# Zero products while the weights load, a new load order and new engine orders in a one-core vision-transformer tower

## Chip, core and metric

One core of one Trainium2 chip. Times are device microseconds of one execution; lower is better. Before: 213.36 us, the median of three runs.

## What is computed

Sixteen images of 3 x 112 x 112 pixels (49 patches of 768 values each) go through one block, in float32:

```
h = LN(W_tok LN(patches) + b)                                  # 768 -> 192 features
h = h + LN(q + Wo softmax(content + position scores) V + bo)   # q = LN(h), 12 heads, relative positions
h = h + F(LN(h))   # attention 2 (12 heads, plain), then an MLP 192 -> 768 -> 192 with exact GELU
```

For the first half of the images F uses all heads and channels; for the second half it is a sum of three masked copies (12, 6 and 4 heads; 192, 96 and 64 channels) with given weights.

## The kernel before

Two images (2 x 49 rows, padded to 2 x 64 partitions) make a lane, two lanes (w = 0, 1) make a step, four steps (n or m = 0 to 3) make the run. The steps of the second half of the images ("small") come first. Nothing is planned at run time: each engine has a list of calls written out by hand, runs it strictly in order, and waits on semaphores inside the calls. So a call that waits holds up everything behind it on its engine, and the lists are what this change is mostly about.

The stages of a step, with the functions and the line that the profile gives them:

- Loads on SP's queue. For each lane xT (patches transposed, for PE, two buffers xT_even and xT_odd) and x (patches as rows, for the moments, one buffer). refill_x and refill_xT wait until the buffer was read. Weights go out in the order written.
- Setup on PE: weight_mean and embedding_shift (gain_product, L1642, six calls of 192 columns each, and each call is two instructions in the trace as float32 products are), fold on DVE, then positions (L1657, from rk and post), position_weights (L1669, from wqt), content_weights (L1680).
- Embedding: first_embed and embed_part (L1428; a step's lane is cut into three thirds of two calls each), front_embed on ACT (L702), moments of the patches (first_patch on DVE in step 0, front_squares on ACT after it, L708), patch_rsqrt on POOL, embed_moments on DVE.
- Front: rsqrt on POOL (L438, L439), first_h and first_query on DVE in step 0, front_h and front_query on POOL after it (L462 to L465, L471), front_queries (transposes on PE, a copy on ACT or DVE).
- Position scores: front_scores on PE (L1483), raw_scores (a copy by ACT L720 or DVE L1084), store_scores and load_scores on SP: the scores go to DRAM and come back skewed (posS, four loads a lane, L330).
- Attention 1: values (L1497), content_queries (L1514), content_scores (L1528), softmax_front on DVE (L1041, L1051, L1056), exp_scores on ACT (L687), transposes (L1379), transposed_probs, attend (L1393, L1398), attended on DVE (L1104, L1105), input_sum, project_first (L1412), sum_moments, sum_centred, hidden (L1025).
- Attention 2: twice_normalised (L1011), turn_norm, n1_columns, projections, second_values, second_scores, softmax_front again, project_second, second_sum.
- MLP: mlp_input (L1011), mlp_turn, n2_columns, then nine (small) or three pairs of fc1 (L1611), gelu on ACT, fc2 (L1629), and result.

POOL also makes the additions query_bias, hidden_shift, hidden_bias, once_normalised and remainder, and sum_gumbel (L520 to L522); ACT makes small_biases, small_projection and kept_weights once. stay_busy(w, bank, count) makes PE multiply a weight tile by itself count times (128 columns, L1638) into a bank that nobody reads.

## Time and profile before

| | us |
|---|---|
| median of 3 runs (212.26 to 213.74) | 213.36 |
| the profiled execution | 213.15 |
| its span, first to last instruction | 211.4 |
| PE busy in it | 192.7 |
| fillers (L1638) among that, 126 instructions | 18.6 |

The rows further down come from that one execution and count from its span's start. A timeline row is: start, length, engine, line, operation, operands, count, and in brackets the idle time of the engine before it with what ended it.

### The profile page before, as it was taken

The page shows a single profiled execution, that of the slowest core. Times are in us where ns is not written, and L with a number is a line of the kernel's source. Part 1 is how long each engine was busy: PE and PEld are TensorE (multiplying, and loading weights), DVE is VectorE, ACT ScalarE, POOL GpSimd, SP SyncE. Part 2 cuts the span into 40 slices and gives each one's busy share as a digit, 9 for nine tenths or more (in the row PEclk, how much of TensorE's full clock was granted, in tenths as well). Part 3 has the DMA queues.
Part 4 walks back from the last instruction along what each step waited for, and adds up shares of the span by engine and source line. Part 5 has one row for each costly group of instructions (what it writes and reads, how often), then busy time and mean ns, then how long its engine had stood idle before and what let it go on. Part 6 is the DMA issues. An engine that isn't in the chain of part 4 may idle for free.

```text
span 211.4 us, 6601 instructions
## 1 busy us (share of the span) xinstructions
PE 192.7 (91%) x2742; PEld 163.7 (77%) x2742; DVE 130.4 (62%) x300; ACT 101.4 (48%) x223; POOL 92.8 (44%) x189
## 2 busy tenths in 40 slices
PE   0999989938999899899989999999998999989994
PEld 0999769926778678678866977977788888879893
DVE  1287130486983779995549878766759874774301
ACT  6201441359635552574646475457763524652230
POOL 4036000689999986038994012692011076401300
PEclk9999999996999999999999999999999999999999
DMA  5898088994456000145000004610000000100101
GB/s 210 300 242 272 22 282 215 305 301 188 130 198 171 3 3 3 63 170 141 0 3 3 0 3 180 194 40 3 3 0 3 3 2 0 40 3 0 37 3 37
DMA packets 8512, 19.96 MB, mean 94 GB/s; under 512 B 1649, under 2 KB 3586, under 8 KB 8482
## 3 DMA queue, kind: packets, MB, share of 16 engines
q1 hardware_dynamic: 7794, 19.16, 28.4%
q8 instruction: 22, 0.36, 0.7%
q10 hardware_dynamic: 688, 0.38, 0.6%
q14 instruction: 8, 0.07, 0.1%
HBM read 14.81 MB, written 4.72 MB: 92 GB/s over the span
## 4 chain that ended last, share of the span: by engine, by line
PE 36%; DVE 8%; POOL 3%; issue 2%; ACT 1%; DVEq 0%; POOLq 0%
PE ps L1629 10%; PE ps L1611 8%; PE ps L1412 3%; PE ps L1545 3%; PE ps L1393 2%; DVE inv L1104 2%; PE ps L1558 2%; PE ps L1398 1%; DVE top L1051 1%; PE ps L1379 1%; PE ps L1514 1%; POOL h L462 1%; PE ps L1405 1%; PE ps L1364 1%; PE ps L1572 1%
## 5 line engine op out<-in xcount | busy, mean ns | idle before, releaser
L438 POOL TENSOR_TENSOR var_eps<-mv,norm_eps 128x1 f32<-128x1 f32 x34 | 7.4, 218 | 59.2 <-DVE mv L998 59.1
L793 ACT ACTIVATE hid<-ps,col 128x196 f32<-128x196 f32 x48 | 17.8, 423 | 25.8 <-PE ps L1611 25.7
L1611 PE MATMUL ps<-n2T,w 96*128 96x196 f32 (+2 forms) x120 | 25.4, 341 | 0.3 <-ACT n2T L694 0.3
L1104 DVE RECIPROCAL inv<-ps 96x196 f32<-96x196 f32 x16 | 22.0, 1372 | 4.8 <-PE ps L1398 4.6
L1611 PEld LDWEIGHTS ps<-n2T,w 96*128 96x128 f32 (+2 forms) x120 | 19.2, 186 | 3.4 <-issue 2.1
L439 POOL TENSOR_TENSOR rstd<-var_eps,minus_half 128x1 f32<-128x1 f32 x34 | 19.5, 572 | 2.7
L1629 PE MATMUL ps<-w_kept,hid 128*113 128x64 f32 (+2 forms) x144 | 20.3, 287 | 0.0
L1629 PEld LDWEIGHTS ps<-w_kept,hid 128*113 128x113 f32 x144 | 18.3, 178 | 1.3 <-issue 0.7
L687 ACT ACTIVATE prob<-sc 128x588 f32<-128x588 f32 x16 | 11.3, 705 | 16.0 <-DVE sc L1056 9.6
L1638 PE MATMUL ps<-wtok 128*128 128x128 f32 x126 | 18.6, 282 | 0.0
L1638 PEld LDWEIGHTS ps<-wtok 128*128 128x128 f32 x126 | 16.0, 191 | 2.4 <-issue 2.1
L1379 PE MATMUL ps<-ident,prob 113*128 113x113 f32 x96 | 12.9, 271 | 5.1 <-ACT prob L687 5.0
L1379 PEld LDWEIGHTS ps<-ident,prob 113*128 113x128 f32 x96 | 9.6, 143 | 7.3 <-ACT prob L687 6.7
L784 ACT ACT_TABLE_LOAD x11 | 14.1, 1283 | 0.2
L480 POOL TENSOR_TENSOR h_beta<-h,row 128x192 f32<-128x192 f32 x8 | 5.2, 657 | 17.4 <-DMA wo<-w_o_dram 17.4
L1545 PE MATMUL ps<-nT,wqkv 96*96 96x98 f32 x128 | 12.7, 251 | 0.0
L1545 PEld LDWEIGHTS ps<-nT,wqkv 96*96 96x96 f32 x128 | 11.6, 163 | 0.8
L488 POOL TENSOR_TENSOR qn_bo<-qn,row 128x192 f32<-128x192 f32 x8 | 4.7, 592 | 14.9 <-PE ps L1412 14.9
L1514 PE MATMUL ps<-qnT,wqk 49*64 49x196 f32 x96 | 10.3, 335 | 0.4 <-DVE v L1069 0.4
L1393 PEld LDWEIGHTS ps<-probT,v 128*32 128x32 f32 x384 | 6.9, 113 | 4.8 <-issue 4.5
L1393 PE MATMUL ps<-probT,v 128*32 128x49 f32 x384 | 9.1, 214 | 1.0 <-DVE probT L1076 1.0
L1076 DVE COPY probT<-ps 128x339 f32<-128x339 f32 x18 | 8.8, 503 | 1.8 <-PE ps L1379 1.8
(139 smaller groups left out, 418.5 us busy)
## 6 DMA issues: line engine op xcount, KB each, us to landing
raw_scores<-raw SPq DMA_DIRECT2D x8, 480.0 KB, 2.9
posS<-raw_scores SPq DMA_DIRECT2D x32, 116.1 KB, 2.9
xt<-x_dram SPq DMA_DIRECT2D x8, 384.0 KB, 7.4
xT_even<-x_t_dram SPq DMA_DIRECT2D x4, 384.0 KB, 6.8
xT_odd<-x_t_dram SPq DMA_DIRECT2D x4, 384.0 KB, 11.8
w<-w_fc_dram SPq DMA_DIRECT2D x2, 576.0 KB, 10.9
out_dram<-res SPq DMA_DIRECT2D x8, 96.0 KB, 1.7
wtok<-w_tok_dram SPq DMA_DIRECT2D x1, 576.0 KB, 4.0
```

Source lines behind the costliest of these rows:

```text
L439: pool.tensor_tensor(rstd[w][:, i, 0:1], var_eps[w][:, i, 0:1], minus_half[:, 0:1], ALU.pow).then_inc(done, 1)
L687: act.activation(dst, src, ACT.Exp).then_inc(prob_ready[a][w], 1)
L784: act.activation(table_out[:, tables[0]:tables[0] + 1], zero[:], function)
L793: last = act.activation(blocks(hid_all[:, j, i, :]), ps[w][:, bank, i * BOTH:(i + 1) * BOTH].rearrange("p (x t) -> p x t", t=TOK), ACT.Gel ...
L1104: link(dve.reciprocal(inv[w][:], ps[w][0:DC, B, 4 * TOK:8 * TOK]))
L1379: last = pe.transpose(ps[w][:, m // 3, (m % 3) * P:(m % 3) * P + ROWS], prob[w][0:ROWS, m, :, :].rearrange("p r t -> p (r t)"), ident[0:RO ...
L1393: pe.matmul(ps[w][part, B, first:first + TOK], vals[:, b, m, :], probT[w][:, m, b * ROW:b * ROW + TOK], start=True, stop=True)
L1514: last = pe.matmul(ps[Q_LANES[i]][r * ROW:(r + 1) * ROW, C, (m % 2) * BOTH:(m % 2 + 1) * BOTH], wqk[half, m, :], blocks(qnT_all[half, m // ...
L1545: last = pe.matmul(ps[w][0:DC, bank, c * 2 * TOK:(c + 1) * 2 * TOK], cols, tokens(nT, w, kc), start=(kc == 0), stop=(kc == 1))
L1611: last = pe.matmul(dst, w1[a:b, kc, cols], blocks(n2T_all[a:b, kc, :]), start=(opened and k == 0 and not (small and i > 0)), stop=(k == le ...
L1629: last = pe.matmul(ps[1][0:ROWS, D3, w * D:w * D + KEEP[v]], hid[w][:, j, i, 0:ROWS], weights[:, c + i, :], start=(j == 0 and i == 0 and w ...
L1638: pe.matmul(ps[w][:, bank, 0:P], wtok[:, 0, 0:P], wtok[:, 0, 0:P], start=True, stop=True)
```

## The change

- A tile of zeros, warm, and one PSUM bank are set by DVE; PE multiplies the tile by itself seven times before it waits for the weights. ACT's second zero fill leaves that bank out.
- Loads: lane 0's patches, then rk and post, then lane 1's patches. The x of step 1 moves up to the place of the xT of step 2, which moves behind the skewed score loads. Later refills go lane 1 first.
- positions moves between the two first_embed calls; content_scores(0) ahead of embed_part(1).
- Choices of engine: mlp_input on POOL for five of eight (both lanes of steps 0 and 1, lane 1 of step 2); n2_columns on DVE for four of eight; transposed_probs 21 on ACT (14 before) and 11 on DVE; raw_scores 14 on ACT (11 before); values 7 on ACT (10 before). ACT's values write only the half of the partitions that isn't zero, and POOL zeroes v1 and v2 once.
- New orders on all engines. The code and PE's list up to embed_part(3) as a diff:

```diff
-            for w in lanes:
-                load_xT(0, w)
-            for w in lanes:
-                load_x(0, w)
+            load_xT(0, 0)
+            load_x(0, 0)
             for dst, src in ((rk, r_kernel), (post, pos_t)):
                 sp.dma_start(dst[:], src).then_inc(keys_loaded, 16)
+            load_xT(0, 1)
+            load_x(0, 1)
             sp.dma_start(wqt[:], w_qt).then_inc(rel_loaded, 16)
...
             for w in lanes:
-                refill_xT(2, w)
+                refill_x(1, w)
             store_scores(0, 0)
             store_scores(0, 1)
             load_scores(0, 0)
             load_scores(0, 1)
+            refill_xT(2, 0)
+            refill_xT(2, 1)
             load_late()
-            refill_x(1, 0)
-            refill_x(1, 1)
             load_attention()
             load_network()
+            refill_xT(3, 1)
             refill_xT(3, 0)
...
+                for vals in (v1, v2):
+                    pool.memset(vals[w][:], 0.0)
...
+            def normalised(n, w, i, src, dst, twice=0):
+                pool.wait_ge(rstd_ready(i)[w], norm_count(n, i))
+                return pool.tensor_scalar(dst, src, mv[w][:, i, 0:1], rstd[w][:, i, twice:twice + 1],
+                                          ALU.subtract, ALU.mult)
...
+            def mlp_input(n, w):
+                if n > 0:
+                    pool.wait_ge(n2T_mm[w], n)
+                normalised(n, w, 5, f2[w][:], nr2[w][:]).then_inc(nr2_ready[w], 1)
...
-                act.activation(ps[w][:].rearrange("p b c -> p (b c)"), zero[:].to_broadcast([P, 4 * 512]),
+                banks = (4, 3)[w]
+                act.activation(ps[w][:, 0:banks, :].rearrange("p b c -> p (b c)"), zero[:].to_broadcast([P, banks * 512]),
                                ACT.Copy).then_inc(zeroed_a, 1)
...
+                    rows_r = slice(r * ROW, (r + 1) * ROW)
                     last = act.activation(
-                        dst[:].rearrange("p b m (r d) -> p (b m) r d", r=2)[:, :, r, :],
-                        ps[w][:, C, 0:D].rearrange("p (x d) -> p x d", d=DV), ACT.Copy, scale=half[:, r:r + 1])
+                        dst[rows_r].rearrange("p b m (r d) -> p (b m) r d", r=2)[:, :, r, :],
+                        ps[w][rows_r, C, 0:D].rearrange("p (x d) -> p x d", d=DV), ACT.Copy)
...
+            dve.memset(warm[:], 0.0)
+            dve.memset(ps[1][:, D3, :], 0.0).then_inc(warm_ready, 1)
...
+            def n2_columns(n, w):
+                size = "s" if is_small(n) else "l"
+                dve.wait_ge(n2T_mm[w], n + 1)
+                affine_columns(w, D3, n2T, c2(f"n2{size}_g"), c2(f"n2{size}_b")).then_inc(n2T_ready[w], 1)
...
+            pe.wait_ge(warm_ready, 1)
+            for _ in range(7):
+                pe.matmul(ps[1][:, D3, 0:P], warm[:], warm[:], start=True, stop=True)
             pe.wait_ge(zeroed_a, 1)
             pe.wait_ge(tok_loaded, TOK_LOADED)
             pe.wait_ge(wtok_c_ready, 1)
             weight_mean()
             embedding_shift()
             first_embed(0)
+            positions()
             first_embed(1)
-            stay_busy(0, C, 4)
-            positions()
-            stay_busy(0, C, 3)
             position_weights()
+            content_weights()
             front_queries(0, 0, FRONT)
-            content_weights()
+            stay_busy(1, D3, 1)
+            front_scores(0, 0)
+            stay_busy(0, D3, 7)
             front_queries(0, 1, FRONT)
-            front_scores(0, 0)
-            stay_busy(0, D3, 5)
+            stay_busy(0, D3, 1)
             front_scores(0, 1)
             stay_busy(0, D3, 2)
             values(0, 0)
             content_queries(0, 1)
             content_queries(0, 2)
             stay_busy(0, D3, 2)
+            content_scores(0, 0)
+            content_scores(0, 1)
             embed_part(1, 0, 0)
-            embed_part(1, 0, 1)
-            embed_part(1, 0, 2)
             embed_part(1, 1, 0)
             embed_part(1, 1, 1)
             embed_part(1, 1, 2)
-            content_scores(0, 0)
-            content_scores(0, 1)
-            embed_part(2, 1, 0)
+            embed_part(1, 0, 1)
+            embed_part(1, 0, 2)
+            transposes(0, 0, 0)
             embed_part(2, 0, 0)
             embed_part(2, 0, 1)
+            embed_part(2, 1, 0)
+            embed_part(2, 1, 1)
+            transposes(0, 1, 0)
             embed_part(2, 0, 2)
-            embed_part(2, 1, 1)
             embed_part(2, 1, 2)
-            stay_busy(0, D3, 7)
-            transposes(0, 0, 0)
+            attend(0, 1, 0)
+            attend(0, 0, 0)
+            input_sum(0, 1)
+            input_sum(0, 0)
+            project_first(0, 1)
+            stay_busy(0, D3, 3)
+            project_first(0, 0)
+            stay_busy(0, D3, 19)
+            front_queries(1, 1, C)
+            front_queries(1, 0, C)
             stay_busy(0, D3, 1)
-            transposes(0, 1, 0)
-            attend(0, 0, 0)
-            input_sum(0, 0)
-            input_sum(0, 1)
-            attend(0, 1, 0)
-            stay_busy(0, D3, 1)
-            project_first(0, 0)
-            front_queries(1, 0, C)
-            front_queries(1, 1, C)
-            stay_busy(0, D3, 1)
-            project_first(0, 1)
             front_scores(1, 0)
-            stay_busy(0, D3, 5)
+            stay_busy(0, D3, 4)
+            turn_norm(0, 0)
             front_scores(1, 1)
-            stay_busy(0, D3, 1)
+            projections(0, 0)
             embed_part(3, 0, 0)
             embed_part(3, 0, 1)
             embed_part(3, 0, 2)
-            turn_norm(0, 0)
             embed_part(3, 1, 0)
             embed_part(3, 1, 1)
             second_values(0, 0)
```

PE's list then goes: second_scores(0,0), projections(0,1), second_values(0,1), values(1,0), transposes(0,0,1), second_scores(0,1), content_queries(1,0), attend(0,0,1), content_queries(1,2), values(1,1), transposes(0,1,1), project_second(0,0), content_queries(1,1), attend(0,1,1), content_scores(1,0), front_queries(2,0), one filler, project_second(0,1), three, mlp_turn(0,0), three, transposes(1,0,0), content_scores(1,1), front_queries(2,1), input_sum(1,0), attend(1,0,0), mlp_turn(0,1), front_scores(2,0), transposes(1,1,0), project_first(1,0), fc1(0,0), input_sum(1,1), front_scores(2,1). Before, both of these stood ahead of fc1(0,0).

The new lists of the others where the prediction follows them:

```
ACT   front_embed(0,0) rel_out front_embed(0,1) wrel_out wqk_out raw_scores(0) x4 queries_out(0) x3
      load_table(Exp) exp(0,0) front_embed(1,1) front_embed(1,0) front_squares(1,1) front_squares(1,0)
      transposed_probs(0,0) exp(0,1) transposed_probs x2 small_biases front_embed(2,0) small_projection
DVE   fold first_patch(0) embedding_bias embed_moments(0,0) first_patch(1) first_h(0) embed_moments(0,1)
      first_query(0) front_queries(0,0) first_h(1) first_query(1) front_queries(0,1) values(0) x2
      softmax_front(0,0) softmax_front(0,1) embed_moments(1,1) embed_moments(1,0) transposed_probs(0,1)
      attended(0,1) attended(0,0) sum_moments(0,1) front_moments(1,1) sum_centred(0,1) sum_moments(0,0)
      front_moments(1,0) sum_centred(0,0) hidden(0,0) front_queries(1,1) front_queries(1,0)
      twice_normalised(0,0) n1_columns(0,0) hidden(0,1)
POOL  patch_rsqrt(1,1) patch_rsqrt(1,0) rsqrt(1,1,1) sum_gumbel rsqrt(1,0,1) query_bias x2 hidden_shift x2
      front_h(1,1) front_h(1,0) rsqrt(1,1,2) rsqrt(0,0,3) rsqrt(1,0,2) front_query(1,1) front_query(1,0)
      query_bias(1,1) hidden_shift(1,0) rsqrt_twice(0,0,4) hidden_bias(0,0) once_normalised(0,0) ...
      rsqrt(2,0,2) front_query(2,0) rsqrt(2,1,2) remainder(0,0) rsqrt(0,0,5) front_query(2,1) mlp_input(0,0)
      rsqrt(3,0,1) rsqrt(0,1,5) remainder(0,1) mlp_input(0,1)
```

## Rows read from the trace of the kernel before

**Rows 1.** The page, busy time of each engine.

```profile
PE 192.7 (91%) x2742; PEld 163.7 (77%) x2742; DVE 130.4 (62%) x300; ACT 101.4 (48%) x223; POOL 92.8 (44%) x189
```

**Rows 2.** Table by stage: stretch, length, busy PE PEld DVE ACT POOL, clock, DMA share.

```profile
43.00:60.00 17.00, 12.36 (x184) 9.35 (x183) 14.08 (x35) 11.44 (x29) 15.43 (x32) 0.90 0.61 210
60.00:92.30 32.30, 31.08 (x574) 25.29 (x574) 25.06 (x54) 15.76 (x37) 21.73 (x41) 1.00 0.20 63
92.30:117.70 25.40, 23.91 (x371) 19.34 (x366) 16.66 (x36) 15.08 (x33) 18.84 (x36) 1.00 0.20 59
117.70:198.00 80.30, 78.41 (x1134) 66.57 (x1127) 57.65 (x115) 41.55 (x92) 24.33 (x50) 1.00 0.10 31
```

**Rows 3.** One line's instructions, L1642: ns shortest/median/longest, first and last start.

```profile
L1642 PE MATMUL ps<-wtok,gain_768th x12: 527/527/660, 5.1 to 8.7; 128*128 128x192 f32 x12
...
L1642 PE MATMUL ps<-wtok,col x12: 326/412/527, 9.1 to 11.8; 128*128 128x192 f32 x12
```

**Rows 4.** Timeline of PE, 5 to 43 us.

```profile
5.09 4.18 PE L1642 MATMUL ps<-wtok,gain_768th 128*128 128x192 f32 x12 [5.09 <-DVE gain_768th L968]
...
11.96 4.10 PE L1428 MATMUL ps<-wtok_c,xT_even 128*128 128x193 f32 x24
...
16.79 2.82 PE L1657 MATMUL ps<-post,rk 96*128 96x97 f32 x24
...
23.22 1.04 PE L1483 MATMUL ps<-wrel,qnT 49*32 49x240 f32 x32
...
31.89 4.17 PE L1428 MATMUL ps<-wtok_c,xT_odd 128*128 128x193 f32 x24
36.00 1.32 PE L1528 MATMUL ps<-qnT,qw 49*49 49x49 f32 x96
...
41.28 1.72 PE L1638 MATMUL ps<-wtok 128*128 128x128 f32 x14
```

**Rows 5.** Timelines of DVE and ACT around the first softmax.

```profile
36.91 0.77 DVE L1041 TENSOR_TENSOR sc<-ps,posS 128x588 f32<-128x588 f32 x1 [5.16 <-PE ps L1528]
...
39.56 0.94 ACT L708 ACTIVATE xt<-xt,emb_mm_odd 128x768 f32<-128x768 f32 x1 [3.12 <-DMA xt<-x_dram]
...
43.77 0.69 ACT L687 ACTIVATE prob<-sc 128x588 f32<-128x588 f32 x1
```

**Rows 6.** Timeline of PE: transposes(0,1,0) and front_scores(1,1).

```profile
48.13 1.06 PE L1379 MATMUL ps<-ident,prob 113*128 113x113 f32 x6 [2.58 <-ACT prob L687]
...
58.07 1.04 PE L1483 MATMUL ps<-wrel,qnT 49*32 49x240 f32 x32
```

**Rows 7.** Table by stage for PE alone: stretch, length, busy, granted clock, DMA.

```profile
49.00:50.00 1.00, 1.00 (x32) 0.50 0.62 241
```

**Rows 8.** Timeline of POOL: sum_gumbel and the front_query pairs of steps 1, 2.

```profile
41.34 0.19 POOL L520 TENSOR_TENSOR gum_sum<-gum,zero 128x1 f32<-128x1 f32 x1
...
52.37 2.00 POOL L471 TENSOR_SCALAR qn<-h,mv,rstd 128x192 f32<-128x192 f32 x2
...
74.46 2.01 POOL L471 TENSOR_SCALAR qn<-h,mv,rstd 128x192 f32<-128x192 f32 x2
```

**Rows 9.** Timeline of PE: fc1(0,0) and content_scores(2,0).

```profile
92.33 0.93 PE L1611 MATMUL ps<-n2T,w 64*128 64x196 f32 x4
...
117.02 0.77 PE L1528 MATMUL ps<-qnT,qw 49*49 49x49 f32 x48
```

**Rows 10.** One line's instructions, L1011 (twice_normalised, mlp_input): ns shortest/median/longest.

```profile
L1011 DVE TENSOR_SCALAR nr<-h,mv,rstd x8: 379/389/636, 60.6 to 176.2; 128x192 f32<-128x192 f32 x8
L1011 DVE TENSOR_SCALAR nr<-f,mv,rstd x8: 350/372/380, 82.1 to 197.3; 128x192 f32<-128x192 f32 x8
```

**Rows 11.** SP's skewed loads; rk's issue, KB and landing; landing of xT_odd.

```profile
28.07 4.45 SPq L330 DMA_DIRECT2D posS<-raw_scores  x8
...
rk<-r_kernel_dram SPq DMA_DIRECT2D x1, 576.0 KB, 10.1
...
DMA to landing us min/median/max: 7.1/11.8/14.6
```

More of the change, by code:

```diff
@@ L1089, in front_queries, with affine_columns @@
                 dve.tensor_copy(qnT[w][:, :, 0:ROWS], turned(ps[w][0:WIDE, bank, 0:2 * P])).then_inc(qnT_ready[w], 1)
+            def affine_columns(w, bank, dst, gain, shift):
+                for c in range(2):
+                    last = dve.tensor_scalar(dst[w][:, c, 0:ROWS], ps[w][0:DC, bank, c * P:c * P + ROWS], gain[:, c:c + 1],
+                                             shift[:, c:c + 1], ALU.mult, ALU.add)
+                return last
             def n1_columns(n, w):
@@ L1770, in _ @@
+            stay_busy(1, D3, 3)
+            transposes(1, 0, 0)
             content_scores(1, 1)
-            mlp_turn(0, 0)
             front_queries(2, 1, C)
-            stay_busy(1, D3, 4)
-            front_scores(2, 0)
-            transposes(1, 0, 0)
-            stay_busy(0, D3, 2)
             input_sum(1, 0)
             attend(1, 0, 0)
+            mlp_turn(0, 1)
+            front_scores(2, 0)
             transposes(1, 1, 0)
+            project_first(1, 0)
+            fc1(0, 0)
@@ L1780, in _ @@
+            input_sum(1, 1)
             front_scores(2, 1)
-            mlp_turn(0, 1)
-            input_sum(1, 1)
-            project_first(1, 0)
             attend(1, 1, 0)
-            fc1(0, 0)
-            stay_busy(1, D3, 5)
-            project_first(1, 1)
             fc1(0, 1)
             fc2(0, 0)
+            project_first(1, 1)
+            fc1(0, 2)
+            turn_norm(1, 0)
             fc2(0, 1)
-            turn_norm(1, 0)
-            fc1(0, 2)
+            projections(1, 0)
@@ L1793, in _ @@
+            fc1(0, 3)
             second_values(1, 0)
-            projections(1, 0)
+            fc2(0, 2)
+            second_scores(1, 0)
+            fc1(0, 4)
             turn_norm(1, 1)
-            fc1(0, 3)
-            second_scores(1, 0)
+            fc2(0, 3)
+            values(2, 0)
             second_values(1, 1)
-            fc2(0, 2)
             projections(1, 1)
-            values(2, 0)
+            content_queries(2, 0)
             transposes(1, 0, 1)
             second_scores(1, 1)
-            content_queries(2, 0)
+            content_queries(2, 2)
@@ L1828, in _ @@
             project_first(2, 0)
+            fc1(0, 7)
+            fc2(0, 6)
+            attend(2, 1, 0)
             input_sum(2, 1)
-            fc1(0, 6)
-            attend(2, 1, 0)
-            fc2(0, 5)
-            fc1(0, 7)
-            project_first(2, 1)
-            fc2(0, 6)
             fc1(0, 8)
             fc2(0, 7)
+            project_first(2, 1)
+            mlp_turn(1, 0)
             turn_norm(2, 0)
             fc2(0, 8)
+            projections(2, 0)
             second_values(2, 0)
-            projections(2, 0)
-            mlp_turn(1, 0)
             mlp_turn(1, 1)
+            stay_busy(0, D3, 2)
+            second_scores(2, 0)
             turn_norm(2, 1)
-            second_scores(2, 0)
-            second_values(2, 1)
+            fc1(1, 0)
             projections(2, 1)
             values(3, 0)
-            fc1(1, 0)
+            second_values(2, 1)
+            transposes(2, 0, 1)
             second_scores(2, 1)
-            transposes(2, 0, 1)
             content_queries(3, 0)
+            attend(2, 0, 1)
             values(3, 1)
-            attend(2, 0, 1)
+            content_queries(3, 2)
             transposes(2, 1, 1)
-            content_queries(3, 2)
+            project_second(2, 0)
             fc1(1, 1)
-            project_second(2, 0)
             attend(2, 1, 1)
-            fc1(1, 2)
             fc2(1, 0)
             content_queries(3, 1)
-            fc1(1, 3)
+            fc1(1, 2)
             project_second(2, 1)
             content_scores(3, 0)
-            fc1(1, 4)
+            fc1(1, 3)
             content_scores(3, 1)
@@ L1869, in _ @@
             fc2(1, 2)
-            fc2(1, 3)
+            stay_busy(0, C, 3)
             transposes(3, 0, 0)
             transposes(3, 1, 0)
-            stay_busy(0, C, 1)
+            input_sum(3, 0)
             attend(3, 0, 0)
-            input_sum(3, 0)
+            input_sum(3, 1)
             attend(3, 1, 0)
+            fc1(1, 4)
+            fc2(1, 3)
+            project_first(3, 0)
             fc1(1, 5)
-            input_sum(3, 1)
-            project_first(3, 0)
+            project_first(3, 1)
             fc2(1, 4)
-            project_first(3, 1)
             fc1(1, 6)
```

384 lines of the change are left out of this document (191 added, 193 removed).

## Prediction

> **What bounds the kernel now.** I read the page's busy line first: PE is busy for 91% of the span, every other engine for 62% or less [rows 1]. The table by stage says where PE is not full: 12.36 of 17.0 us between 43 and 60, but 31.08 of 32.3, 23.91 of 25.4 and 78.41 of 80.3 in the stages after it [rows 2]. So from 60 us on PE is the bound and only work taken off it, or work done earlier, counts; before 60 us the bound is a chain of waits, and there an order can win. PE's part of the timeline, with DVE's and ACT's beside it, shows that chain.
>
> - PE's first two groups run slowly. The clock column of the stages stands at 1.00 there, yet twelve products of 192 columns take 527 ns each, and the later ones of the same form come down to 326 [rows 3]: the durations show the lower of the two levels (1.2 and 2.4 GHz) in a stretch that the column gives as full. The first group takes 4.18 us from 5.09 on, and the embedding starts only at 11.96 [rows 4].
> - The first softmax starts on DVE at 36.91 and had waited 5.16 us for content_scores on PE; on PE these stand at 36.00, right behind 4.17 us of embed_part(1) [rows 4, 5].
> - Its exponential starts on ACT at 43.77, though DVE had finished three instructions of 0.77 us by 39.3: ACT's queue ahead of it holds front_squares, the first of which waited until 39.56 for its patches, and small_biases [rows 5]. So PE stands before the second lane's transposes until 48.13, and then the granted clock is at 0.50 (1.2 GHz) at 49 us [rows 6, 7].
>
> **The change part by part.** The sum is made against the profiled execution: 213.15 us, of which the span is 211.4. It lies 0.21 under the median of 213.36. Times "after" are worked out from the durations of before, step by step, in the new orders.
>
> *Products on zeros.* Two memsets on DVE (the trace has none into PSUM; 512 columns by the 0.77 us for 588 [rows 5] make 0.7, between 0.2 and 1), then seven calls of 128 columns. Twelve cold instructions took 4.18 us [rows 4], which is 0.70 a call of 192 columns, 0.46 in proportion for 128, so 3.3 us: from about 1.8 to 5.1, done as the first real product becomes possible at 5.09. Nothing waits for them. At the high level both real groups would take 24 x 0.17 = 4.1 us where they take 6.9 (5.09 to 11.96): the gain lies between 0 (the zeros don't lift the clock) and 2.8. I take 2.4, since the clock may rise inside the first group. If the zeros overran, each call would cost at most 0.46.
>
> *Loads in another order.* rk lands 10.1 us after its issue, behind 2.1 MB [rows 11]; behind 1.3 MB now, at the same rate, near 10 us instead of 13.3. positions (2.82 us [rows 4]) therefore finds its data when it follows first_embed(0) at 11.7, and hides lane 1's later patches. Seven fillers go. front_scores(0,0) comes out at 19.5 instead of 23.22 [rows 4]: 3.7 earlier. Lane 1, whose patches now land later, gains 2.4. All four score copies on ACT instead of three cost 0.57 more there, in line. The skewed loads of the scores are issued at 25.4 instead of 28.07 [rows 11]. Next patches (x of step 1) ride among the loads, so front_squares no longer waits for DMA; in exchange xT of step 2 is issued behind the eight skewed loads, near 30, and I let it land at 35 to 36, when embed_part(2) wants it.
>
> *content_scores ahead of embed_part(1), exp ahead of the squares.* 36.00 becomes 36.00 - 2.5 (earlier queries) - 4.2 (the embedding moved behind) = 29.3. The scores from DRAM land near 30.3, so they are late next: softmax starts 6.6 earlier. Its exponential follows at once: 32.7 instead of 43.77, 11 earlier. The second lane's softmax follows the first directly; its transposes come at 38.5 instead of 48.13, 9.6 earlier. PE then has no hole of the kind that stands before the slow stretch at 49, which gives back another 1.4 us of half-speed work.
>
> *What takes the lead away: POOL.* Step 1's front cannot follow at that pace. embed_part(1) now ends at 34.7, squares at 36.2 and 37.4, and from 38.3 POOL runs without a gap: sum_gumbel 0.8, two rsqrt 1.7, four bias additions 2.4, two front_h 4.8, three rsqrt 2.4, two front_query 2.0, together 14.1: to 52.4. Before, POOL went from sum_gumbel at 41.34 to the end of front_query at 54.37 [rows 8]. So of 9.6 us only 2.0 are left here. The nineteen fillers (0.25 each by seven in 1.72 [rows 4], 4.5 in all) stand in this wait: they cost nothing as long as POOL is what is late, and 4.5 if not. front_scores(1,1) starts at 55.2 instead of 58.07 [rows 6]: 2.9 earlier.
>
> *What keeps it: the second attention of step 0.* It doesn't need POOL's front of step 1. hidden(0,0) stands on DVE at 49.4, so turn_norm, projections and second_values of lane 0 fill PE between 54 and 61 among embed_part(3), where before embed_part(3) ran alone. Followed through the queues, with POOL still gapless up to mlp_input(0,1) at about 81, fc1(0,0) comes at 85.7 instead of 92.33 [rows 9]: 6.6 earlier, of which 1.3 is PE work (front_scores(2,1), input_sum) that now stands behind it. content_scores(2,0) ends at 111.9, where before it started at 117.02 and took 0.77 [rows 9]: 5.8 earlier, with one fc1 (0.93) and one fc2 group (0.9) more done. In PE's work the lead is 5.3 at the first point and about 7.4 at the second.
>
> *The rest.* From 117.7 to 198 PE is busy for 97.6% [rows 2]; the same products remain, with two fillers more (+0.5). I give this stretch nothing, between -2 (its idle time gone) and +3.
>
> *Changes of engine.* Five mlp_input go to POOL, where the same kind of operation takes about 1.0 us (two front_query in 2.00 [rows 8]) instead of 0.37 on DVE [rows 10]: 0.64 later each, 3.2 if all stood on PE's path. mlp_turn waits for them and everything behind it on PE waits too, but fc1 and fc2 groups stand around it; I take 0 to 0.5. ACT's values keep two instructions with the same columns over half the partitions: between a gain of 0.2 and nothing, nothing taken. The new memsets on POOL run while it is idle anyway, before its first moments; the shorter zero fill isn't waited for. The other moves between ACT and DVE are in the walk.
>
> DVE's normalisation took 379 to 636 ns for one form [rows 10], so meeting POOL stretched it by at most 0.26. The Trainium skill (SBUF — State Buffer, "Who interferes with whom") says that DVE and GpSimd hold a shared port as an exclusive lock for a whole instruction, so that the loser fully blocks. By that rule each added POOL operation could hold DVE for all of its 1.0 us, 5 us for five, and the sum would be 1; by the row it is 1.3 at most, and DVE isn't the bound.
>
> **Sum.** A lead of 5.3 to 7.4, less up to 0.5 for mlp_input and 0.5 for fillers: I take 6.0. 213.15 - 6.0 = 207.2.
>
> **Rivals.**
>
> A. *POOL is the bound up to 90 us.* For: in my walk it has no gap from 38 to 81, and it reaches the end of front_query(2) at 76.6, where before it was there at 76.47 [rows 8]. Against: before, PE used that result only at 81, so POOL had room. If it binds, the lead is what front_scores(1,1) shows: 2.9, 210.3.
>
> B. *The zeros don't lift the clock.* For: nothing in this trace shows such products. Against: PE's clock in rows 3 and 7 follows what PE was doing. Then the 2.4 us come back in front of everything: 209.6.
>
> C. *DVE and POOL block each other.* The 5 us above: 212.2. Against it stands the small stretch of rows 10.
>
> D. *The moved xT of step 2 comes late; slower than before.* The four xT_odd loads took 7.1 to 14.6 us to land [rows 11]. Issued at 30.2 behind the skewed loads and landing after 14.6, it holds embed_part(2,0,0) until 44.8 instead of 35.4, and on PE's queue transposes(0,1,0) and both attend stand behind it. The nineteen fillers still run after them, so front_queries(1,1), 51.2 in my walk, comes at 45.8 + 9.4 + 4.5 = 59.7, and all later work 8.5 late: 215.7. It eats the lead if the load lands after 42.4 (35.4, plus 1 of slack, plus 6). Against: the traffic it would queue behind is 0.9 MB, less than before.
>
> E. *More gain.* The fuller order also removes idle time and fillers after 118: a lead of 9, 204.2.
>
> **How the numbers follow.** Forecast (205 to 209) 0.50, A 0.15, B 0.10, C 0.05, D 0.07, E 0.13. About 1% (2.1 us) is what a measurement here can tell from no change. Faster by over 1%: forecast, B, E and two thirds of A, 0.83; within: C and the rest of A, 0.10; slower: D, 0.07. The range goes from 203.0 to 211.5, leaving out D, C and the far end of E.
>
> **What would show it.** Right: the first group of real products at 326 ns and under 3 us; front_scores(0,0) near 19.5; first softmax near 30 with exp right behind it; no stretch at 0.50; front_scores(1,1) near 55; fc1(0,0) near 86; POOL gapless from 38 to 81. Wrong: first group at 527 ns (B); embed_part(2,0,0) waiting for DMA past 36 (D); PE idle on POOL between 64 and 92 (A); a lead at 92 that is gone by 198, which no step of mine allows for.

## Result and profile after

The changed kernel took 211.64 us (median of 20 executions, 208.89 to 213.71); the kernel before 213.36 beside it. The ratio is 0.987 [0.984, 0.990]: 1.3% faster, some 2.8 us, where 6.0 were forecast. (Ratios leave out disturbed executions, so they aren't the ratios of the medians.) 207.2 was too low and the range (203.0 to 211.5) was missed at its upper end. Executions are sorted by their mean granted clock: one at 1.0 took 209.6, eight at 0.991 to 0.992 had a median of 210.5, eight at 0.984 of 211.9, three at 0.975 to 0.976 of 213.5; the profiled one (212.85, span 211.0) is one of those at 0.984 and 1.2 us above the median, so its rows show less of a lead than the ratio does.

The table by stage of the changed kernel, with the columns of [rows 2]:

```profile
43.00:60.00 17.00, 13.01 (x113) 10.63 (x104) 8.09 (x20) 8.95 (x23) 16.20 (x29) 0.86 0.58 190
60.00:92.30 32.30, 30.63 (x538) 23.71 (x544) 24.35 (x53) 17.99 (x41) 24.44 (x49) 0.97 0.24 77
92.30:117.70 25.40, 24.58 (x395) 19.53 (x387) 17.99 (x40) 12.01 (x27) 17.88 (x33) 1.00 0.19 59
117.70:198.00 80.30, 78.37 (x1168) 66.43 (x1165) 57.93 (x116) 41.17 (x90) 27.07 (x53) 1.00 0.10 31
```

The stage that should have gained, 43 to 60, is the one where PE has least to show: 113 instructions instead of 184, at a clock of 0.86 instead of 0.90. POOL is busy for 16.2 of its 17 us. Behind 60 us the rows are nearly those of before.

PE's part of the timeline, to be held against [rows 4, 6, 9]:

```profile
5.04 3.32 PE L1670 MATMUL ps<-wtok,gain_768th 128*128 128x192 f32 x12
...
10.14 2.13 PE L1456 MATMUL ps<-wtok_c,xT_even 128*128 128x193 f32 x12
13.00 2.92 PE L1685 MATMUL ps<-post,rk 96*128 96x97 f32 x24 [0.73 <-DMA post<-pos_t_dram]
...
20.64 1.03 PE L1511 MATMUL ps<-wrel,qnT 49*32 49x240 f32 x32 [0.25 <-DVE qnT L1114]
...
30.56 1.32 PE L1556 MATMUL ps<-qnT,qw 49*49 49x49 f32 x96
...
39.65 0.74 PE L1407 MATMUL ps<-ident,prob 113*128 113x113 f32 x6
...
47.07 4.41 PE L1666 MATMUL ps<-wtok 128*128 128x128 f32 x38
53.98 0.45 PE L1490 MATMUL ps<-ident,qn 113*113 113x113 f32 x2 [2.50 <-POOL qn L475]
54.97 0.61 PE L1490 MATMUL ps<-ident,qn 113*113 113x113 f32 x2 [0.54 <-POOL qn L475]
...
56.07 1.84 PE L1511 MATMUL ps<-wrel,qnT 49*32 49x240 f32 x32
57.84 2.07 PE L1666 MATMUL ps<-wtok 128*128 128x128 f32 x8
59.71 0.59 PE L1392 MATMUL ps<-ident,nr 113*96 113x113 f32 x2
60.23 1.84 PE L1511 MATMUL ps<-wrel,qnT 49*32 49x240 f32 x32
...
90.78 0.93 PE L1639 MATMUL ps<-n2T,w 64*128 64x196 f32 x4
```

Read it from the top: the first scores come 2.6 us earlier (20.64 for 23.22), content_scores 5.4, the second lane's transposes 8.5 (39.65 for 48.13). Then nineteen fillers, 2.5 us without work, and front_scores(1,1) at 60.23, which is 2.2 *later* than before. From 55.1 to 61.9 every product takes nearly twice its time; the table by the microsecond (columns as above) says why, for the granted clock is at 0.50 there:

```profile
54.00:55.00 1.00, 0.46 (x3) 0.28 (x3) 0.40 (x1) 1.00 (x2) 1.00 (x2) 1.00 0.83 298
55.00:56.00 1.00, 1.00 (x4) 0.74 (x4) 0.38 (x1) 0.98 (x2) 1.00 (x3) 0.56 0.74 203
...
61.00:62.00 1.00, 1.00 (x25) 0.21 (x9) 0.93 (x5) 0.00 (x0) 0.92 (x3) 0.53 0.20 73
62.00:63.00 1.00, 1.00 (x19) 1.00 (x12) 0.93 (x5) 0.82 (x2) 0.86 (x3) 1.00 0.06 23
```

The view of PE's waits between 47 and 91 us (us in total, times, longest) has three lines:

```profile
PE ps L1490 <- POOL qn L475: 3.0, 2, 2.5
PE ps L1407 <- ACT prob L711: 0.9, 2, 0.5
PE ps L1440 <- DVE avT L1137: 0.7, 1, 0.7
```

The first is front_queries(1), which waits for front_query(1) on POOL; the other two lie behind 80 us. So from 54.97 to 80.6 PE has no idle time of even 0.1 us. What front_query(1) stood behind, and two norms of step 0, on POOL and DVE:

```profile
42.03 0.19 POOL L537 TENSOR_TENSOR gum_sum<-gum,zero 128x1 f32<-128x1 f32 x1 [1.05 <-DMA wo<-w_o_dram]
...
46.35 0.18 DVE L1023 BATCH_NORM_AGGREGATE mv<-stats 128x2 f32<-128x6 f32 x1
...
52.10 0.42 DVE L1050 SCALAR_TENSOR_TENSOR h<-yc,rstd,h_beta 128x192 f32<-128x192 f32 x1 [0.78 <-POOL rstd L443]
...
52.92 2.00 POOL L475 TENSOR_SCALAR qn<-h,mv,rstd 128x192 f32<-128x192 f32 x2
...
59.97 0.19 POOL L442 TENSOR_TENSOR var_eps<-mv,norm_eps 128x1 f32<-128x1 f32 x1
```

front_query(1) ends at 54.92 (54.37 before). hidden(0,0), the row at 52.10, waits for rsqrt(0,0,3). And the last row is rsqrt(0,1,3), lane 1 of the *first* attention: its moments are there at 46.5, POOL comes to it at 59.97. Late as these two are, none of PE's waits is for them.

A lead that no single row shows is PE's work left. I count the products that PE's list still has at a row, fillers left out, at their median durations behind 62 us, and ask how much earlier than the kernel before the changed one has as little left (an estimate, good to about 1 us). Profiled executions, at times of the kernel before:

| lead in us at | 52 | 64 | 72 | 90 | 205 |
|---|---|---|---|---|---|
| changed kernel | 7.9 | -1.8 | -0.1 | 0.0 | 0.3 |
| e3_dve | 9.2 | 0.0 | 0.9 | 1.0 | 1.1 |
| e5_embed | 9.3 | 6.4 | 1.1 | 0.8 | 1.1 |
| e6_dve2 | 8.0 | 1.6 | 3.2 | 3.2 | 3.5 |
| e8_mlp | 8.3 | -1.3 | 0.5 | -3.8 | -3.7 |
| e9_all | 10.9 | 8.8 | 2.3 | 0.3 | 0.6 |
| e12_chain | 10.4 | 8.5 | 7.5 | 5.6 | 5.9 |
| e14_hold | 7.3 | 5.4 | 4.4 | 2.0 | 2.3 |

Two things hold in every line. What a kernel leads by at 90 us it leads by at the end, within 0.4. And at 52 each of these leads by 7 or more: the case is decided between 52 and 90. The changed kernel has lost its whole lead by 64.

Executions also differ ahead of all this. With the same calls on PE up to there, front_scores(0,0) starts between 18.63 (e2_late) and 22.15 us (e13_exp): the first group takes 2.2 to 3.6 us, and positions waits up to 1.9 us for post. So the points that matter are better counted from each execution's own first scores (us; the forecast's from its 19.5):

| | first scores at | front_query(1) ends | front_scores(1,1) | fc1(0,0) | last two apart |
|---|---|---|---|---|---|
| forecast | 19.5 | 32.9 | 35.7 | 66.2 | 30.5 |
| before | 23.22 | 31.2 | 34.9 | 69.1 | 34.3 |
| changed kernel | 20.64 | 34.3 | 39.6 | 70.1 | 30.6 |
| e4_cold | 20.65 | 34.2 | 37.6 | 68.0 | 30.5 |
| e5_embed | 19.35 | 34.2 | 37.6 | 70.6 | 33.0 |
| e6_dve2 | 21.92 | 30.7 | 34.3 | 65.6 | 31.3 |
| e10_hold | 18.84 | 34.4 | 39.8 | 70.0 | 30.2 |
| e12_chain | 19.43 | 30.6 | 35.2 | 65.7 | 30.4 |
| e14_hold | 19.89 | 33.3 | 37.9 | 68.8 | 30.9 |

Counted so, the changed kernel has no lead left at fc1(0,0), though some PE work has moved behind it: what these two executions differ by is the earlier first scores.

### The profile page after: what moved, and what is told of

Read it like the earlier page. It is cut to its first block, busy times and chain, and to the rows that moved or that the text cites. A ratio compares the mean times of both kernels' runs of the same rounds, so it can differ in the third digit from the quotient of the medians.

```text
span 211.0 us, 6626 instructions
## 1 busy us (share of the span) xinstructions
PE 195.5 (93%) x2752; PEld 164.4 (78%) x2752; DVE 131.2 (62%) x304; ACT 98.1 (46%) x215; POOL 98.8 (47%) x198
## 4 chain that ended last, share of the span: by engine, by line
PE 52%; DVE 14%; POOL 7%; issue 4%; ACT 1%; DVEq 0%; POOLq 0%
PE ps L1657 9%; PE ps L1639 9%; PE ps L1573 5%; PE ps L1440 4%; DVE inv L1136 4%; PE ps L1407 3%; PE ps L1586 3%; PE ps L1542 3%; PE ps L1511 3%; PE ps L1421 2%; DVE top L1076 2%; PE ps L1456 2%; PE ps L1600 2%; PE ps L1426 2%; DVE sc L1066 1%
## 5 line engine op out<-in xcount | busy, mean ns | idle before, releaser
L442 POOL TENSOR_TENSOR var_eps<-mv,norm_eps 128x1 f32<-128x1 f32 x34 | 6.9, 204 | 60.1 <-DVE mv L1023 60.1
L1666 PEld LDWEIGHTS ps<-wtok 128*128 128x128 f32 x122 | 16.5, 203 | 2.0 <-issue 1.8
L744 ACT ACTIVATE raw<-ps 128x480 f32<-128x480 f32 x14 | 7.4, 566 | 9.8 <-PE ps L1511 9.8
L674 ACT ACTIVATE probT<-ps 128x339 f32<-128x339 f32 x21 | 8.8, 454 | 5.8 <-PE ps L1407 5.6
L1094 DVE TENSOR_TENSOR v<-ps,half 128x384 f32<-128x384 f32 x9 | 4.9, 551 | 9.0 <-PE ps L1586 6.6
L1066 DVE TENSOR_TENSOR sc<-ps,posS 128x588 f32<-128x588 f32 x8 | 6.1, 763 | 7.0 <-DMA posS<-raw_scores 5.7
L1511 PE MATMUL ps<-wrel,qnT 49*32 49x240 f32 (+1 forms) x256 | 9.9, 426 | 0.5 <-DVE qnT L1114 0.5
```

The lines of the kernel that those rows point to most:

```text
L1511: last = pe.matmul(ps[r][tok, C, c * 3 * WIN:(c + 1) * 3 * WIN], qnT[w][half, c, tok], moving, start=True, stop=True)
L1666: pe.matmul(ps[w][:, bank, 0:P], wtok[:, 0, 0:P], wtok[:, 0, 0:P], start=True, stop=True)
```

## The experiments

My first theory, T1, was that the lead dies at the front of step 1, through POOL's late front_query and through the half clock behind PE's idle time. T5 is that something else is late next, and T6 that this is the chain of norms of step 0's second attention. All ratios are to the kernel before, run beside; the changed kernel's is 0.987.

**e1_fill, e2_late, e7_both (the two together): cover and loads.**

```diff
-            stay_busy(0, D3, 19)
+            stay_busy(0, D3, 31)
             front_queries(1, 1, C)
+            stay_busy(0, D3, 3)
             front_queries(1, 0, C)
-            stay_busy(0, D3, 1)
+            stay_busy(0, D3, 2)
```

> Nineteen fillers become 31, and the two calls of front_queries(1) get three and two behind them, so that PE is busy until POOL's front_query(1,1) is there at 53.9. Theory T1 (the lead is lost at the front of step 1, partly by POOL's late end, partly by the half clock that follows PE's 2.5 us of idle time there): no clock row below 1.00 between 51 and 62 us, front_scores(1,0) 1.04 us instead of 1.84, front_scores(1,1) near 58.3 instead of 60.2, and 1.5 to 2.5 us less than the changed kernel (ratio to the kernel before near 0.977, and less spread between executions). Theory T2 (only POOL's lateness counts, the half clock falls where PE has nothing to do anyway): the clock may stay up, but the time stays within 0.5 us of the changed kernel (ratio 0.987).

0.986 [0.979, 0.992] (209.97 us). The clock stood at 1.00 from 51 to 62 and front_scores(1,1) came at 58.65, as T1 said, yet the ratio shows no gain; in this profile the clock was at 0.50 from 43.7 to 47.1 instead. So the run doesn't separate the clock from the rest: the fillers moved the stretch. Its two executions at a mean clock of 1.0 took 208.4 and 209.4.

```diff
+            load_late()
             refill_xT(2, 0)
             refill_xT(2, 1)
-            load_late()
```

> The late rows and wo are issued ahead of step 2's xT instead of behind. T1: sum_gumbel no longer waits 1.05 us for wo, query_bias and all behind it on POOL come 1 us earlier, front_query(1,0) ends at 53.9 instead of 54.9, 0.5 to 1.5 us less. Rival (the transfers share one rate, what wo gains xT(2) loses): xT of step 2 lands up to 2.7 us later, embed_part(2,0,0) waits past 38, and the time is the same or up to 1 us more.

0.986 [0.981, 0.992]. POOL no longer waits for wo, but xT of step 2 is 3.35 us late, and transposes(0,1,0) starts at 42.40 instead of 39.65. Losing 2.75 us there cost nothing: a first sign that this lead is not used (in a single execution, whose first scores came 2.0 us earlier).

> e1_fill and e2_late together: 31, 3 and 2 fillers, and the late rows and wo ahead of step 2's xT. If the two are independent, their medians add to 2.5 to 3 us less than the changed kernel (ratio 0.975 to 0.978). If both only keep the clock up, the second adds nothing: ratio 0.983 to 0.987, as each alone.

1.002 [0.998, 1.005], slower than either alone. xT(2) late pushes project_first(0,0) to 49.98, the 31 fillers then run to 57.6, and front_query(1) had ended at 55.56: here 2 us of them stand on the path.

**e3_dve and e6_dve2: POOL relieved.** e3_dve computes step 1's front_h on DVE:

```diff
-            front_h(1, 1)
-            front_h(1, 0)
...
+            first_h(1, 1)
+            first_h(0, 1)
             sum_moments(0, 1)
-            front_moments(1, 1)
```

> The two front_h(1) move from POOL (2.2 us each) to DVE (first_h, about 0.8 each), which waits there; ACT's squares of step 2 and kept_weights move behind raw_scores(1); nineteen fillers become nine, because PE would else hold the queue until 51.5. T1: front_query(1,1) ends near 49.7 instead of 53.9, the second near 51.5, no idle time of PE over 1 us there, front_scores(1,1) near 55, and 3.5 to 5 us less than the changed kernel (ratio to the kernel before 0.965 to 0.972). Theory T3 (the front of step 1 doesn't decide, the second attention of step 0 and the fc groups do): less than 1 us.

0.996 [0.993, 0.999], 0.9% more than the changed kernel, though front_query(1,1) ended at 49.33. Timelines of DVE and PE:

```profile
52.18 0.64 DVE L1048 SCALAR_TENSOR_TENSOR h<-yc,rstd,h_beta 128x192 f32<-128x192 f32 x1 [1.64 <-POOL rstd L443]
...
53.35 0.66 DVE L1112 COPY qnT<-ps 113x226 f32<-113x226 f32 x2
```

```profile
51.30 0.72 PE L1491 MATMUL ps<-ident,qn 113*113 113x113 f32 x2 [1.47 <-POOL qn L475]
...
54.07 1.84 PE L1512 MATMUL ps<-wrel,qnT 49*32 49x240 f32 x32 [1.58 <-DVE qnT L1112]
```

The wait went from POOL to DVE's queue: the copies of the queries stand behind hidden(0,0), which waits for a norm on POOL. PE is idle for 3.8 us in three pieces, and the clock is at 0.50 from 50.8 to 57.6. e6_dve2 clears that:

```diff
-            hidden(0, 0)
             front_queries(1, 1, C)
             front_queries(1, 0, C)
+            hidden(0, 0)
...
-            stay_busy(0, D3, 19)
+            stay_busy(0, D3, 12)
             front_queries(1, 1, C)
+            stay_busy(0, D3, 6)
```

> The kernel e3_dve with what was late next there cleared: DVE copies both transposed queries ahead of hidden(0,0), kept_weights are spread behind second_queries on ACT, front_scores(1,1) stands ahead of turn_norm(0,0), and 26 fillers in four places keep PE busy until the scores. T1 (the front of step 1 decides): front_scores(1,0) at 52.5 to 53 instead of 56.1, front_scores(1,1) at 55 instead of 60.2, no clock row below 1.00, 3 to 4 us less than the changed kernel (ratio 0.970 to 0.975). T5: PE waits behind it, and less than 1.5 us is gained.

0.982 [0.979, 0.985] (209.23 us). With the copies ahead of hidden(0,0), ACT's queue cleared and PE kept busy, front_scores(1,1) comes at 56.24 and the clock stays at 1.00 from 40 to 68. PE's timeline:

```profile
21.92 1.04 PE L1512 MATMUL ps<-wrel,qnT 49*32 49x240 f32 x32 [0.25 <-DVE qnT L1112]
...
56.24 1.04 PE L1512 MATMUL ps<-wrel,qnT 49*32 49x240 f32 x32 [0.20 <-ACT raw L742]
...
87.52 0.93 PE L1640 MATMUL ps<-n2T,w 64*128 64x196 f32 x4
```

In time that is 0.5% by the ratios, some 1 us, where T1 expected 3 to 4. Counted from the first scores it is more: fc1(0,0) comes 4.5 us earlier than in the changed kernel's execution, and 2.4 earlier than in e4_cold's, where the clock is up. Its own first scores are 1.3 us later than the changed kernel's; whether those of its other executions are isn't known, so why the time follows by so little stays open.

**e4_cold: no products on zeros.** 

```diff
-            for _ in range(7):
-                pe.matmul(ps[1][:, D3, 0:P], warm[:], warm[:], start=True, stop=True)
```

> The seven products on zeros are left out, all else stays (the output is unchanged). The first two groups then take 4.2 and 2.7 to 3.0 instead of 3.3 and 2.1 us, and the first embedding starts 1.8 us later. T1: this lead of 1.8 us ends where POOL holds step 1's front, so the time changes by less than 0.7 us. Rival: what the front gains passes through to the end, 1.5 to 2.0 us more.

0.997 [0.994, 1.000]: 1.0% more than the changed kernel, some 2 us. The rival was right and T1's expectation wrong. The first group is back at a median of 527 ns an instruction. That POOL would absorb a lead from ahead of it doesn't hold: from the first scores to the end of front_query(1) it is 34.2 us here and 34.3 in the changed kernel, so POOL's run moves with the front. The profiled pair doesn't show the gain itself, as the changed kernel's execution waited for post (first scores at 20.65 and 20.64). It shows the clock: here at 1.00 up to 210 us, with 3.4 us from front_query(1) to front_scores(1,1) where the changed kernel took 5.3.

**e10_hold: is the first attention's lead used?**

```diff
+            stay_busy(0, D3, 12)
             attend(0, 1, 0)
...
-            stay_busy(0, D3, 19)
+            stay_busy(0, D3, 7)
```

> Twelve of the nineteen fillers behind project_first(0,0) move ahead of attend(0,1,0): the first attention of step 0 is held back by 2.8 us, PE's work stays the same. If the lead of 8.5 us that the changed kernel has at transposes(0,1,0) isn't used behind it (T1): within 0.7 us of the changed kernel. If that lead is what the gain consists of (the prediction): 2 to 3 us more.

0.990 [0.985, 0.995], median 210.66: holding that attention back by 2.8 us costs nothing that can be measured. The lead of 8.5 us at [rows 6] is real and unused. DVE's timeline:

```profile
50.37 0.42 DVE L1050 SCALAR_TENSOR_TENSOR h<-yc,rstd,h_beta 128x192 f32<-128x192 f32 x1 [0.32 <-POOL rstd L443]
```

hidden(0,0) comes 31.5 us behind the first scores, as in the changed kernel, although its attention is later: POOL's list holds it, and front_query(1) stands where it stood.

**e8_mlp and e11_mlp0: the engine of mlp_input.** On DVE's list, e8_mlp (five calls, the first shown) and e11_mlp0 (two):

```diff
             second_sum(0, 1)
             embed_moments(3, 1)
+            mlp_input(0, 0)
             softmax_front(1, 1, 0)
```

```diff
             softmax_front(1, 0, 0)
+            mlp_input(0, 0)
             second_sum(0, 1)
```

> The five mlp_input that went to POOL go back to DVE. The prediction took 0 to 0.5 us for the change of engine (POOL 1.0 instead of 0.37 us each, with other work on PE around it): 0 to 0.5 us less than the changed kernel. Rival A (POOL bounds up to 90 us): POOL comes free 1 us earlier at each, 1.5 to 3 us less. Rival C (the two engines block each other): up to 5 us less.

1.015 [1.010, 1.019]: 2.8% *slower*. Timelines of DVE and PE:

```profile
84.60 0.35 DVE L1031 TENSOR_SCALAR nr<-f,mv,rstd 128x192 f32<-128x192 f32 x1
```

```profile
85.01 0.40 PE L1392 MATMUL ps<-ident,nr 113*96 113x113 f32 x2 [2.74 <-DVE nr L1031]
```

The operation is short (0.35 against 1.01 us on POOL) and starts 2.3 us after POOL had it done in the changed kernel, because that is where DVE's list comes to it. mlp_turn and everything behind it on PE waits, and the clock is at 0.50 from 86 to 88.

> Only the two mlp_input of step 0 go back to DVE, the first behind softmax_front(1,0,0), that is at 82.8 instead of 82.3 on POOL; the second behind softmax_front(1,1,0), near 88 instead of 86.9. The prediction's term (0 to 0.5 us lost by POOL's longer operation): within 0.5 us of the changed kernel. Theory from e8_mlp (what counts is the place in the queue, not the engine's duration): here 0.5 to 1 us later than on POOL, so 0.5 to 1.5 us more, against 4.6 us where DVE came to it at 84.6.

0.995 [0.992, 0.998]: 0.8% slower, some 1.7 us. Step 0's first one is done 63.2 us behind the first scores, where POOL had it done after 61.7. So the move to POOL was a gain against both of these places on DVE's list, and in both the shorter operation came later; an earlier place on DVE wasn't tried.

**e5_embed, e9_all, e13_exp, e12_chain: useful work in the hole.** All write step 3's embedding to bank D3, which is free until mlp_turn(0,0), and put it where the fillers stood (e5_embed's list):

```diff
-            stay_busy(0, D3, 19)
+            stay_busy(0, D3, 5)
+            embed_part(3, 1, 0)
...
+            embed_part(3, 0, 2)
+            stay_busy(1, B, 6)
             front_queries(1, 1, C)
```

> The embedding of step 3 (4.2 us of PE) is written to bank D3 instead of C, so that it need not wait for step 1's score copies, and stands where nineteen fillers stood; its loads go ahead of the attention's and the MLP's weights; six fillers follow it. Theory T4 (the lead is a hole of PE between 47 and 62, filled with products that nobody needs or run at half clock; it comes back only if useful work stands in it): 3 to 4 us of embedding leave the stretch after 62, the clock stays up, 2 to 4 us less than the changed kernel (ratio to the kernel before 0.968 to 0.978). Rival T5 (behind 62 a chain through DVE, ACT and POOL is late next, the embedding only hid it): PE stands idle between projections(0,0) and second_scores(0,1) instead, and the time is within 1 us of the changed kernel.

0.997 [0.993, 1.000]. T5 held: the lead of 9.3 at 52 is still 6.4 at 64 and 1.1 at 72, with the clock at 0.50 from 64.8 to 71.6. PE's timeline:

```profile
60.29 1.16 PE L1664 MATMUL ps<-wtok 128*128 128x128 f32 x8
63.74 0.57 PE L1598 MATMUL ps<-k,q 32*49 32x98 f32 x24 [2.29 <-DVE v L1094]
```

DVE's v stood behind hidden(0,1), and that behind rsqrt(0,1,3) on POOL at 58.61. Here, with the hole filled, the second attention of step 0 is what is late, and its norms are in POOL's list behind step 1's front and six other calls.

> e6_dve2 with step 3's embedding (bank D3, 4.2 us) in the place of 19 of its fillers, and all queues in the order in which the second attention of step 0 needs them: on POOL rsqrt(0,1,3) and rsqrt_twice(0,1,4) ahead of the biases, on DVE hidden(0,1) right behind hidden(0,0), on PE the projections of both lanes one behind the other. Theory T6 (up to 92 us the time is set by step 0's chain of norms through the queues of POOL and DVE; useful work in the hole counts only if that chain follows): the embedding out of the stretch behind 60 and the chain earlier, PE's second_scores(0,1) at 66 to 68 instead of 72, 4 to 6 us less than the changed kernel (ratio to the kernel before 0.960 to 0.970). T5 (something else is late next): as e6_dve2, ratio 0.982, or worse.

1.008 [1.004, 1.012], worse than before, with the largest lead of all at 64 (8.8). ACT's and PE's timelines:

```profile
65.64 0.94 ACT L730 ACTIVATE xt<-xt,emb_mm_odd 128x768 f32<-128x768 f32 x1 [3.54 <-DMA xt<-x_dram]
...
68.66 0.69 ACT L709 ACTIVATE prob<-sc 128x588 f32<-128x588 f32 x1
```

```profile
61.05 0.57 PE L1599 MATMUL ps<-k,q 32*49 32x98 f32 x24
63.42 0.58 PE L1524 MATMUL ps<-wv,qnT 113*49 113x48 f32 x16 [1.81 <-DVE sc L1081]
69.40 1.39 PE L1408 MATMUL ps<-ident,prob 113*128 113x113 f32 x6 [5.40 <-ACT prob L709]
```

The exponential could have gone at 63.3 and stood on ACT behind squares that waited for patches until 65.64.

```diff
             kept_weights(0)
+            exp_scores(0, 0, 1)
             front_squares(3, 0)
             kept_weights(1)
             front_squares(3, 1)
             kept_weights(2)
-            exp_scores(0, 0, 1)
```

> e9_all with one call moved: exp_scores(0,0,1) on ACT stands ahead of front_squares(3,0) and two kept_weights instead of behind them. If the loss of e9_all was this one wait (T6): transposes(0,0,1) at 65 instead of 69.4, the 6 us without PE work and the half clock behind them gone, 3.5 to 6 us less than e9_all (ratio to the kernel before 0.98 to 0.99, against 1.008). If e9_all had other waits right behind it (lane 1's second exponential, the late patches of step 3, which still stand ahead of it): less than 2 us.

1.002 [0.997, 1.006]: 0.6% less than e9_all, where 3.5 to 6 us were expected, and the intervals overlap. PE then stood 3.85 us at content_queries(1,0), for values(1,0,0), still behind the same squares.

e12_chain puts every call of that chain ahead of what merely stands there:

```diff
+            front_query(1, 1)
+            rsqrt(1, 0, 2)
+            front_query(1, 0)
             rsqrt(0, 0, 3)
...
+            rsqrt(0, 1, 3)
             query_bias(1, 1)
+            rsqrt_twice(0, 0, 4)
+            query_bias(1, 0)
+            rsqrt_twice(0, 1, 4)
...
             exp_scores(0, 0, 1)
             values(1, 0, 0)
+            exp_scores(0, 1, 1)
...
+            front_squares(3, 0)
```

> e9_all with what stopped it cleared: there the lead of 11.9 us at 62 was lost at exp_scores(0,0,1), which stood on ACT behind the squares of step 3, whose patches landed at 65.6. Here ACT does the squares of step 2 right behind the two embeddings, the exponentials of step 0's second attention ahead of the squares of step 3, DVE both second softmaxes one behind the other, PE both second_scores likewise with eight fillers behind them. T6 (the chain of step 0 through the queues decides up to 92, and work in the hole counts once nothing is queued ahead of that chain): transposes(0,0,1) at 64 to 65 instead of 71.9, no clock row below 1.00, a lead of 5 us or more at 92 kept to the end, ratio to the kernel before 0.962 to 0.975. T5: another wait takes its place before 92, ratio 0.98 or above.

0.974 [0.971, 0.977], 207.26 us: faster than both kernels, with 4 executions at a mean clock of 0.999 or 1.0. PE's timeline:

```profile
19.43 1.04 PE L1510 MATMUL ps<-wrel,qnT 49*32 49x240 f32 x32 [0.25 <-DVE qnT L1112]
...
54.67 1.04 PE L1510 MATMUL ps<-wrel,qnT 49*32 49x240 f32 x32
...
61.26 0.57 PE L1599 MATMUL ps<-k,q 32*49 32x98 f32 x24
62.07 0.57 PE L1599 MATMUL ps<-k,q 32*49 32x98 f32 x24 [0.24 <-DVE v L1092]
...
65.19 0.75 PE L1408 MATMUL ps<-ident,prob 113*128 113x113 f32 x6
...
85.10 0.93 PE L1638 MATMUL ps<-n2T,w 64*128 64x196 f32 x4
```

Both second_scores of step 0 are out by 62.6 (72.62 is where the changed kernel starts the second), and fc1(0,0) stands at 85.10. How much of this the order of the norms gives isn't shown: it has e6_dve2's front, and counted from the first scores fc1(0,0) comes after 65.7 us here and 65.6 there. Against e6_dve2 the ratios differ (0.974 and 0.982); the two profiled executions differ by 2.5 us ahead of their first scores and by 2.4 at the end.

e14_hold adds e10_hold's twelve fillers to it:

```diff
+            stay_busy(0, D3, 12)
             attend(0, 1, 0)
```

> e12_chain with twelve fillers ahead of attend(0,1,0): step 0's first attention 2.8 us later, as in e10_hold, where it cost nothing. If in e12_chain that chain is what decides up to 92 (T6): 2 to 2.8 us more than e12_chain (ratio 0.983 to 0.988). If POOL or something else still decides there: less than 1 us more.

0.988 [0.981, 0.994], 1.4% or 2.9 us more than e12_chain: the hold that was free in the changed kernel costs its full 2.8 us here. T6 expected that, but the hold moved more than that chain. In this list DVE computes step 1's h behind attended(0), and POOL's norm for front_query(1) waits for it. POOL's timeline, e12_chain and then e14_hold:

```profile
45.89 0.31 POOL L442 TENSOR_TENSOR var_eps<-mv,norm_eps 128x1 f32<-128x1 f32 x1 [2.64 <-DVE mv L1021]
```

```profile
49.05 0.31 POOL L442 TENSOR_TENSOR var_eps<-mv,norm_eps 128x1 f32<-128x1 f32 x1 [4.90 <-DVE mv L1021]
```

From the first scores, front_query(1) ends 2.7 us later and front_scores(1,1) stands 2.7 us later; in e10_hold both stayed within 0.2. So the pair shows that the time follows when step 1's front moves and doesn't when it stays. It can't tell T6 from T1.

## Why the prediction was wrong

*The front, by its steps.* Zeros: 2.4 forecast; the two real groups took 5.1 us (5.04 to 10.14) instead of 6.9, 1.8, and the whole kernel 1.2 to 2 (e4_cold). The clock rose inside the first group, as assumed; rival B is out. front_scores(0,0): 19.5 forecast, 20.64 measured; positions waited for post until 13.00, and other executions with this front lie on both sides of 19.5. First softmax: 30.3 forecast, 32.36, and then the scores from DRAM were late, as the text said. Exponential right behind it: 34.77. transposes(0,1,0): 38.5 forecast, 39.65. All of the right kind, 1 to 2 us short.

***POOL's term and the cover behind it are the step that failed:* "to 52.4", and "they cost nothing as long as POOL is what is late" with no stretch at 0.50.** Together they put front_scores(1,1) at 55.2; it came at 60.23. Of these 5.0 us, 1.1 is the later front. POOL's term was mis-sized by 1.4 more: front_query(1) ends 34.3 us behind the first scores instead of 32.9, and 1.05 of that is a wait for wo, whose issue behind xT(2) the text did not count. (Its run also starts at 40.0 and not 38.3, with squares and two patch_rsqrt ahead of it.) The last 2.5 lie between front_query(1) and front_scores(1,1), 5.3 us instead of 2.8. The nineteen fillers end at 51.48, 2.5 us short of POOL's first query, and from 55.1 on the clock is at 0.50 for 6.8 us, some 3.4 us of PE's time. The sum had no term for it. With the clock at 1.00 there, e4_cold took 3.4.

That is all of the miss at fc1(0,0): forecast at 85.7, measured at 90.78, 5.1 late, and from front_scores(1,1) to it 30.5 us were forecast and 30.6 measured. With step 1's front earlier, e6_dve2 and e12_chain reach fc1(0,0) 65.6 and 65.7 us behind their first scores, against 66.2 forecast, 70.1 in the changed kernel and 68.0 in e4_cold, with the clock up. In whole times the clock shows as well: the changed kernel took 209.6 at a mean clock of 1.0 (one execution) and 211.9 at 0.984, so some 2.3 us go with the clock and 2.4 above the forecast stay. That e12_chain's 207.26 is the forecast's number doesn't confirm it, as that is a kernel with other lists.

*"What keeps it: the second attention of step 0. It doesn't need POOL's front of step 1"* is wrong as it is worded. On PE's list that attention's turn_norm and projections stand behind front_queries(1) and front_scores(1,0), so it waits for POOL's front with them. Its norms are late too: rsqrt(0,0,3) stands behind both front_h(1), rsqrt_twice(0,0,4) behind both front_query(1), and rsqrt(0,1,3) behind six more calls; hidden(0,0), forecast at 49.4, came at 52.10. But in the changed kernel this cost PE nothing that the trace shows, as it has no idle time between 54.97 and 80.6. These norms are the next limit: they show where step 3's embedding fills the hole (e5_embed).

*The rest* was right in the main: behind 92 us nothing is gained or lost, and a lead at 90 lasts. The growth of the lead up to content_scores(2,0) didn't come: it ends at 118.3, 27.5 us behind fc1(0,0), where 26.2 were forecast.

*Rivals.* A's number, 210.3, is close to 210.6 (0.987 of 213.36), and POOL is its engine; but PE waits for POOL only up to 55, not 90, front_query(2,0) ends at 76.86 (75.85 and 1.01), 3 us before PE's 79.92, and front_scores(1,1) is 2.2 late where A has it 2.9 early. The number is luck. C is out: moving mlp_input to POOL gained, not cost. The Trainium skill (SBUF — State Buffer, "Who interferes with whom") has DVE and GpSimd shut each other out where both want their shared port pair; the loss that rival C made of it is in no run here. D is out: embed_part(2,0,0) starts at 36.58, right behind the products before it, and in e2_late 3.35 of such a wait cost nothing. E is out, as 211.64 lies above the forecast. *Changes of engine* were given a loss of 0 to 0.5 and were a gain against the two other places that were run (e8_mlp, e11_mlp0).

## What to carry to other kernels

Where each engine runs a written list, a lead is worth what the list that it meets next lets through. Before crediting a chain with its gain, walk every small operation ahead of the call that the bound engine will wait for (here those ahead of front_query(1) on POOL) through its list, with their own waits, and check that the fillers reach the end of that wait. Then hold the forecast against the trace interval by interval, from a point that both have: a late row far down the list (here fc1(0,0)) may have lost everything long before it. An operation that comes late, like rsqrt(0,1,3), costs nothing unless the bound engine waits for it. An operation's engine is chosen by when that engine's list reaches it as well as by its duration. Test a lead by holding it back, and look at what else the hold moves before you read the result.

## What was not expected of the hardware

The granted clock fell to 0.50 (1.2 GHz) for 6.8 us of which PE was busy for nearly all: it fell at 55.1, behind 2.5 and 0.54 us without products, when work was there again. And at the start the column stands at 1.00 again while L1670's first form takes 326 to 657 ns, as in [rows 3]: there only the durations tell.
